# Graph attention, fp16 halves of h: transposed by the DMA instead of by TensorE

**Profile.** How to read it: one execution, slowest core, us unless ns; L and a number is a source line. 1 busy time by engine, 2 the same in 40 slices (tenths; PEclk the granted TensorE clock), 3 DMA queues, 4 the chain that set the end, 5 groups by cost and what they waited for, 6 DMA issues and landing times.

```text
span 504.1 us, 12996 instructions
## 1 busy us (share of the span) xinstructions
PE 474.9 (94%) x4074; PEld 383.0 (76%) x4074; DVE 468.1 (93%) x1032; ACT 316.7 (63%) x904; POOL 371.8 (74%) x776
## 2 busy tenths in 40 slices
PE   4989999999999999999999999999999999999983
PEld 2658877887778788778878877887787788778863
DVE  6447999999999999999999999999999999999876
ACT  4476766766676677667667766766776676667520
POOL 3677788787778878777887787778778777876511
PEclk9799999999999999999999999999999999999998
DMA  8020212040121204012120402212040221001021
GB/s 238 26 67 1 69 64 70 2 131 3 62 70 65 70 1 131 3 62 69 65 69 2 133 1 66 68 64 68 4 129 3 68 65 64 2 11 56 1 78 49
DMA packets 27371, 28.62 MB, mean 57 GB/s; under 512 B 9895, under 2 KB 27304, under 8 KB 27304
## 3 DMA queue, kind: packets, MB, share of 16 engines
q1 hardware_dynamic: 26502, 27.79, 17.5%
q10 hardware_dynamic: 802, 0.00, 0.1%
HBM read 15.21 MB, written 12.58 MB: 55 GB/s over the span
## 4 chain that ended last, share of the span: by engine, by line
DVE 54%; issue 22%; PE 17%; ACT 2%; POOL 2%; DMA 1%; DVEq 1%; POOLq 0%; SPq 0%; ACTq 0%
DVE Ew L534 17%; DVE ex L599 6%; PE ps_m L834 6%; DVE f L561 5%; DVE hT_lo L628 5%; DVE bn L620 5%; DVE f L550 3%; DVE f L572 3%; PE ps_o L712 3%; DVE uhv L608 3%; DVE adj_m L648 2%; DVE mv L639 2%; DVE rden L546 1%; DMA x_in<-x 1%; ACT ex L445 1%
## 5 line engine op out<-in xcount | busy, mean ns | idle before, releaser
L712 PEld LDWEIGHTS ps_o<-uhv,Ew 128*128 128x128 f32 x1536 | 235.6, 195 | 2.2 <-issue 2.1
L712 PE MATMUL ps_o<-uhv,Ew 128*128 128x33 f32 x1536 | 231.0, 235 | 0.8 <-DVE f L550 0.8
L534 DVE SCALAR_TENSOR_TENSOR Ew<-ps_X,adj_m 128x384 f32<-128x384 f32 x256 | 129.6, 548 | 5.5 <-PE ps_X L688 5.3
L450 ACT ACTIVATE ef<-f,minus_one 128x384 f32<-128x384 f32 x64 | 39.4, 615 | 89.6 <-POOL f L338 89.3
L338 POOL TENSOR_TENSOR f<-f,b 128x384 f32<-128x384 f32 x64 | 65.0, 1016 | 22.3 <-DVE f L550 22.2
L323 POOL TENSOR_SCALAR veps<-mv 128x1 f32<-128x1 f32 x64 | 30.0, 469 | 68.8 <-DVE mv L639 68.5
L310 POOL TENSOR_TENSOR gate<-gate,Hb 128x384 f32<-128x384 f32 x64 | 75.1, 1173 | 5.7 <-ACT h L411 5.0
L333 POOL TENSOR_TENSOR xh<-x_in,h 128x384 f32<-128x384 f32 x64 | 64.2, 1003 | 3.8 <-ACT h L411 3.6
L834 PEld LDWEIGHTS ps_m<-proj,thT 128*128 128x128 f32 x384 | 47.9, 191 | 21.9 <-issue 15.0
L755 PE MATMUL ps_hv<-W_hi,hT_hi 128*128 128x384 f16 x192 | 62.3, 325 | 1.8 <-DVE W_lo L665 1.8
L739 PE MATMUL ps_g<-W_hi,hT_hi 128*128 128x384 f16 x192 | 63.5, 331 | 0.0
(11 more groups left out here) (92 smaller groups left out, 1099.0 us busy)
## 6 DMA issues: line engine op xcount, KB each, us to landing
x_in<-x SPq DMA_DIRECT2D x15, 768.0 KB, 5.1
out<-o_sb SPq DMA_DIRECT2D x15, 768.0 KB, 3.6
adj_in<-adjT SPq DMA_DIRECT2D x16, 64.0 KB, 4.9
out<-o_sb SPq DMA_DIRECT2D x4, 192.0 KB, 1.9
W_sb<-W SPq DMA_DIRECT2D x1, 576.0 KB, 4.6
x_in<-x SPq DMA_DIRECT2D x1, 576.0 KB, 6.1
W_sb<-HwT SPq DMA_DIRECT2D x1, 576.0 KB, 7.5
x_in<-x SPq DMA_DIRECT2D x1, 192.0 KB, 2.6
```

The source lines that it names most:

```text
L534: dve.scalar_tensor_tensor(out=Ew[:, u, :].rearrange("p (a i) -> p a i", a=UG), in0=ps_X[u % 2][:, 0:UG * P].rearrange("p (a i) -> p a i", ...
L712: last = pe.matmul(ps_o[:, cols], Ew[:, u, pos * P:(pos + 1) * P], uhv[:, k % RING, cols], start=True, stop=True)
```

**Timings so far.**

- measured, median of 3: 506.47 us (506.38 to 506.78)
- the profiled execution's own time: 506.02 us
- its span in the trace: 504.1 us
- granted TensorE clock, mean: 0.989
- busy: TensorE matmul / VectorE: 474.9 us (94%) / 468.1 us (93%)
- busy: GpSimd / ScalarE: 371.8 us (74%) / 316.7 us (63%)
- chain that ended last: VectorE 54%, issue 22%, TensorE 17%

**Task.**

```python
h = maximum(layernorm(x), 0)                      # 128 x 384 per sample
hv = einsum('bnd,ade->bane', h, W)                # h @ W, heads side by side
th = tanh(hv)
attn = leaky(th @ w_src + swap(th @ w_dst), 0.2)  # 128 x 128 per head
attn = softmax(where(adj, attn, -999.0))
f = elu(einsum('banm,bame->bane', attn, hv) + b)
gate = sigmoid(h @ H_w.T + H_b)
out = x + gate * f + (1 - gate) * h
```

**Change tried.** ScalarE casts h itself to fp16 and VectorE subtracts that from h, both before any transpose, into `h_half` (two halves, two samples). One `dma_start_transpose` per sample, issued by SyncE, turns the 128 x 768 fp16 values into six transposed 128 x 128 blocks in `hT`, which holds three samples. The three fp32 transposes of h on TensorE and the two reads of them out of PSUM are gone. The cast follows h in ScalarE's slot; the subtraction stands at the end of VectorE's slot, ahead of the first two exponentials of the next. SyncE's loads and stores are put between the transposes.

```diff
--- before.py
+++ after.py
@@ -102,8 +102,8 @@
         nbias = sb("nbias", [P, RING, 1])
         h = sb("h", [P, RING, D])
         xh = sb("xh", [P, RING, D])
-        hT_hi = sb("hT_hi", [P, 2, D], F16)
-        hT_lo = sb("hT_lo", [P, 2, D], F16)
+        h_half = sb("h_half", [P, 2, 2, D], F16)
+        hT = sb("hT", [P, 3, 2, D], F16)
         th = sb("th", [P, 2, D])
         thT = sb("thT", [P, 2, D])
         gate = sb("gate", [P, RING, D])
@@ -160,7 +160,7 @@
         norm_ready = sem("norm_ready")
         h_ready = sem("h_ready")
         xh_ready = sem("xh_ready")
-        hT_made = sem("hT_made")
+        hT_here = [sem("hT_here0"), sem("hT_here1"), sem("hT_here2")]
         hi_ready = sem("hi_ready")
         lo_ready = sem("lo_ready")
         w_hi_ready = sem("w_hi_ready")
@@ -255,14 +255,24 @@
                 sp.dma_start(row[:, :], v.rearrange("(o d) -> o d", o=1).broadcast_to((P, D))).then_inc(b_here, 16)
             sp.wait_ge(shifts_split, 1)
             sp.dma_start(shifts_tab[0:3, :], shifts_part[:, :, :]).then_inc(shifts_here, 16)
-            load(1, 1, 2 * DG)
-            load(2, 0, 3 * DG)
-            load(3, 1, 4 * DG)
-            for q in range(NQ - 4):
-                store(q, q % 2, (q + 1) * DG)
-                load(q + 4, q % 2, (q + 5) * DG)
-            for q in range(NQ - 4, NQ - 1):
-                store(q, q % 2, (q + 1) * DG)
+            def transpose_h(n):
+
+                sp.wait_ge(lo_ready, n + 1)
+                need(sp, gate_made, n - 2)
+                sp.dma_start_transpose(hT[:, n % 3, :, :].rearrange("p t (c i) -> p (t c) i", c=KC),
+                                       h_half[:, n % 2, :, :].rearrange("p t d -> p (t d)")).then_inc(hT_here[n % 3], 16)
+
+            for n in range(NB):
+                transpose_h(n)
+                if n in (0, 2, 6):
+                    q = (1, 2, 3)[(0, 2, 6).index(n)]
+                    load(q, q % 2, (q + 1) * DG)
+                q = (n - 11) // DG
+                if n % DG == 3 and q >= 0:
+                    store(q, q % 2, (q + 1) * DG)
+                    if q + 4 < NQ:
+                        load(q + 4, q % 2, (q + 5) * DG)
+            store(NQ - 2, NQ % 2, (NQ - 1) * DG)
 
             for b in range(DG):
                 sp.wait_ge(o_ready, NB - DG + b + 1)
@@ -382,10 +392,6 @@
                 n = k
                 n1, n2, m = n + 1, n + 2, n - LAG
                 r0, r2 = k % RING, (k + 2) % RING
-                if live(n1):
-                    act.wait_ge(hT_made, n1 + 1)
-                    need(act, gate_made, n1 - 1)
-                    act.copy(hT_hi[:, (k + 1) % 2, :], ps_T[:, 0:D]).then_inc(hi_ready, 1)
                 if k % GB == 1:
                     open_gate(k - 1)
                 if live(n):
@@ -407,9 +413,13 @@
                     act.wait_ge(norm_ready, n2 + 1)
                     need(act, mix_step, (n2 - RING) * 3 + 2)
                     need(act, xh_ready, n2 + 1 - RING)
-                    need(act, hT_made, n2 + 1 - RING)
+                    need(act, lo_ready, n2 + 1 - RING)
                     act.activation(h[:, r2, :], x_in[:, r2, :], ACT.Relu, bias=nbias[:, r2, :],
                                    scale=rstd[:, r2, :]).then_inc(h_ready, 1)
+                    act.wait_ge(h_ready, n2 + 1)
+                    if n2 >= 2:
+                        act.wait_ge(hT_here[(n2 - 2) % 3], ((n2 - 2) // 3 + 1) * 16)
+                    act.copy(h_half[:, k % 2, 0, :], h[:, r2, :]).then_inc(hi_ready, 1)
                 if k % GB == 0 and live(n - GB):
 
 
@@ -588,7 +598,7 @@
 
             def slot(k):
                 n = k
-                n1, n3, m, c = n + 1, n + 3, n - LAG, n - LAG - 1
+                n2, n3, m, c = n + 2, n + 3, n - LAG, n - LAG - 1
                 r3, km = (k + 3) % RING, k - LAG
                 if k % GB == 0 and live(n - 1):
 
@@ -621,12 +631,6 @@
                 if live(m):
                     weigh(km, 2)
                     weigh(km, 3)
-                if live(n1):
-
-                    p1 = (k + 1) % 2
-                    dve.wait_ge(hi_ready, n1 + 1)
-                    dve.tensor_tensor(hT_lo[:, p1, :], ps_T[:, 0:D], hT_hi[:, p1, :], ALU.subtract)\
-                        .then_inc(lo_ready, 1)
                 if live(c):
                     mix(km - 1, 0)
                 if not live(n):
@@ -655,6 +659,11 @@
                     mix(km - 1, 3)
                 if live(n) and live(m):
                     divide(km)
+                if live(n2):
+
+                    dve.wait_ge(hi_ready, n2 + 1)
+                    dve.tensor_tensor(h_half[:, k % 2, 1, :], h[:, (k + 2) % RING, :], h_half[:, k % 2, 0, :],
+                                      ALU.subtract).then_inc(lo_ready, 1)
                 if live(n):
                     first_weights(km + 1)
 
@@ -729,8 +738,8 @@
                 n = k
                 n1, m, km = n + 1, n - LAG, k - LAG
                 r0, r1, p0 = k % RING, (k + 1) % RING, k % 2
-                hi = [hT_hi[:, p0, c * P:(c + 1) * P] for c in range(KC)]
-                lo = [hT_lo[:, p0, c * P:(c + 1) * P] for c in range(KC)]
+                hi = [hT[:, k % 3, 0, c * P:(c + 1) * P] for c in range(KC)]
+                lo = [hT[:, k % 3, 1, c * P:(c + 1) * P] for c in range(KC)]
                 hv, g = ps_hv[p0][:, 0:D], ps_g[:, 0:D]
 
                 def gate_and_attend(c):
@@ -749,21 +758,12 @@
 
 
                 if live(n):
-                    pe.wait_ge(hi_ready, n + 1)
+                    pe.wait_ge(hT_here[n % 3], (n // 3 + 1) * 16)
                     need(pe, uhv_ready, n - 1)
                     for c in range(KC):
                         pe.matmul(hv, hi[c], W_hi[:, 0, c, :], start=(c == 0), stop=False)
                         pe.matmul(hv, hi[c], W_lo[:, 0, c, :], start=False, stop=False)
 
-                if live(n1):
-                    pe.wait_ge(h_ready, n1 + 1)
-                    need(pe, thT_ready, n)
-                    need(pe, lo_ready, n1)
-                    for c in range(KC):
-                        last = pe.transpose(ps_T[:, c * P:(c + 1) * P], h[:, r1, c * P:(c + 1) * P], ident[:, :])
-                    last.then_inc(hT_made, 1)
-                if live(n):
-                    pe.wait_ge(lo_ready, n + 1)
 
                 q = k // GB - 1
                 if k % GB == 1 and live(n - 1 - GB):
@@ -804,8 +804,7 @@
 
                 if live(n):
                     pe.wait_ge(th_ready, n + 1)
-                    if live(n1):
-                        pe.wait_ge(lo_ready, n1 + 1)
+                    need(pe, thT_ready, n)
                 for c in range(KC):
                     if live(n):
                         last = pe.transpose(ps_T[:, c * P:(c + 1) * P], th[:, p0, c * P:(c + 1) * P], ident[:, :])
```

**Predicted.** The prediction took VectorE to bound the kernel: 64 samples losing 0.3 us each at the subtraction, less some 3 us given back by TensorE, made 16 us more, so 522 us, range 503 to 600 us.

**Outcome.** Change in run time: +3.1%.

The kernel after takes 521.97 us (median of 4 runs, 521.02 to 523.01), beside 506.43 us for the kernel before on the same chip: ratio 1.0306, interval 1.0279 to 1.0334. The profiled execution has a span of 519.0 us, 14.9 us more than before.

What follows compares the result with a forecast made beforehand.

Steps and rivals of the forecast that it cites:

- VectorE setting the pace: Steady state: VectorE, busy 98.59 of 100 us, bounds the kernel; at most its idle 1.4%, some 6 us, can come back.
- TensorE's 0.49 us per sample: Three transposes of h leave TensorE, 0.49 us per sample; VectorE keeps all its operations, so little comes back.
- some 3 us: Whole kernel: what TensorE's freed time gives back in all, taken off the loss.
- the subtraction would collide with the addition x + h: End of VectorE's slot: subtraction with both operands in SBUF meets GpSimd's addition, losing up to 0.5 us.
- a mean of 0.3: Mean loss per sample, in us, from VectorE's subtraction at the slot's end; in some slots it might delay GpSimd instead.
- the predicted 16 net: Whole kernel: 64 x 0.3 us lost at the subtraction, less 3 us given back by TensorE, 16 us slower.
- The route to "not slower": Subtraction always before GpSimd's x + h, and VectorE's operation on h no longer colliding; faster 0.15, within 0.2% 0.05 overall.
- the collision on the operation with h: VectorE's operation on h, overlapping GpSimd's addition to the gate, took 1.24 us against its usual 0.56; it might move away.
- The 501 us put on this route: Kernel time forecast if the subtraction always precedes GpSimd's addition and the operation on h stops colliding.
- That the transfer hides unless it costs more than a slot: DMA of 192 KB has some 7 us to land; hides if transposing costs under three times a 1.9 us store; failure one in five.
- the estimate of 7.9 us for six in series: DMA transpose of one sample: six 128x128 blocks at 1309 ns each, one after another; no trace showed it.

**Why the prediction was right, and which of its terms was not.**

The prediction was 522 us with VectorE setting the pace; 521.97 us were measured, 3.1% more than before. The main cause is a collision between VectorE and GpSimd. Once the subtraction that makes the low half of h reads both operands from SBUF at the end of the slot, it waits inside the instruction for GpSimd's x + h. With the kernel after changed only in this instruction, so that in the same place it read an operand in PSUM (and compared, which leaves the low half out), it took 0.55 us in place of 1.15, and the kernel took 495.6 us in place of 522.0, with all the transposes by the DMA still in it. With everything computed and GpSimd's x + h made to wait for the subtraction, the subtraction took 0.56 us.

- That VectorE sets the pace, so that TensorE's 0.49 us per sample would bring little: held. TensorE's busy share fell from 97.5% to 94%, VectorE's went from 98.6% to 98.4%. With the three transposes put back, their result unread, the kernel took 524.2 us, 2.2 us more; the prediction had put some 3 us on them.
- That the subtraction would collide with the addition x + h: held, but mis-sized. I expected a loss of up to 0.5 us in one slot, in the other that the subtraction might come first, and a mean of 0.3. In the first it lost 0.48 us (1.03 against 0.55), as its rows said. In the other, for which the prediction had no row, x + h began 0.02 us ahead (261.59 and 261.61 us) and the subtraction took 1.40 us; in the steady state it came clear ahead only once. It averaged 1.146 us against 0.549 before: 0.60 us more, twice the 0.3, or 38.3 us in all.
- What made the sum right in spite of this is a term that the prediction did not have. In every second slot VectorE caps the exponentials of two samples (128x24), and that small operation had waited for GpSimd's addition to `f`, 0.91 us on average; the late subtraction now pushes it to the end of that addition, and it took 0.24 us, 21.4 us less in all. The 38.3 us and this come to 16.9 us, beside the predicted 16 net. So the size was partly luck: the subtraction was put at half its cost, and a saving of about the other half was not seen. In the slot with the cap the two nearly cancel (0.85 us against 0.82), and what is left is the 0.48 us of the other slot.
- The route to "not slower" needed the collision on the operation with h to move away. It did (0.87 to 0.56 us), but onto the multiplication with the gate (0.56 to 0.87 us), so that it brought nothing. The 501 us put on this route has no sum behind it: that collision alone was worth nearly 20 us (55.5 us against 35.9 for the operation with h).
- That the transfer hides unless it costs more than a slot: held. 192 KB of six blocks landed in 2.5 us after issue, against 1.9 us for a plain store of that size; TensorE waited for it once, at the start (5.7 us). The Trainium skill (VectorE: DVE Perf Modes, The three transpose paths) gives 1309 ns for one block of 128x128 by this path; the estimate of 7.9 us for six in series, worked out from it, is not what this trace shows.
- The prediction did not name this rival: that TensorE's wait for exponentials made late by the subtraction (12.3 us in all), and not the collision, was the cause. With the subtraction moved behind the first two exponentials that wait was gone and the kernel took 518.2 us, 3.8 us less, so it carries a small part at most; the subtraction then collided with the addition to `f`.

By the Trainium skill (SBUF — State Buffer, SBUF: two separate sides) an operation of VectorE with two SBUF inputs and one of GpSimd that reads SBUF exclude each other, and "the other fully blocks". The traces agree: with x + h begun at 254.38 us and 1.00 us long, the subtraction begun at 254.78 ended at 255.81; with one operand in PSUM the same overlap cost nothing.

Not settled: why the collision on the operation with h moved to the one with the gate. The PSUM version is 10 us faster than the kernel before, with or without the transposes on TensorE (495.5 and 495.6 us). Its trace puts this on shorter waits in the cap of the exponentials: two slots took 14.20 us in place of 14.67, and the cap 0.57 in place of 1.04, since it began 0.46 us later into the addition to `f`. That fits the extra 0.55 us instruction that now stands ahead of it, but no run isolated which of the moved instructions brought it.

**What to carry to other kernels.**

Before moving an operation of VectorE from a PSUM operand to two operands in SBUF, look at what GpSimd does at the time when it will run: in a kernel where VectorE is 98% busy, time lost inside an instruction is lost to the kernel unless it shortens another wait behind it (here 38.3 us were lost in one and 21.4 gained in another), and it shows as busy time, not as a wait. Compare the mean duration of each group with its shortest instruction to find such time. Taking a collision away by making the other engine wait can cost more than the collision (535.4 us against 522.0): that engine's next results come late, and the collision can come back on another operation.

**What was not expected of the hardware.**

- Two engines that exclude each other take turns: after x + h the subtraction got in, and GpSimd's next addition, issued back to back, took 1.30 us in place of 1.01.
- A 128x24 operation of VectorE, reading one tensor in SBUF and writing SBUF, took 1.04 us when it began with GpSimd's addition, 0.57 when it began 0.46 us into it, and 0.22 at its end: the price is what is left of GpSimd's instruction, not one's own size.
- TensorE can be busy for 99.7 us of each 100 and the kernel be no slower than at 97.4 (495.5 and 495.6 us), with VectorE busy for 447.8 us in place of 454.6.
- With the transposes in the same queue the 768 KB loads landed in 6.3 us in place of 5.1 and the stores in 4.7 in place of 3.6, with no wait of VectorE for a load between 100 and 500 us.
